# A fused graph-convolution and expert kernel: the start of the first layer rearranged

## The diff under test

The seven small inputs of the first layer and the identity matrix come packed in one array and in one transfer on ScalarE's queue; the identity leaves the table, which is loaded after the first two units. ScalarE takes a square root of a constant at its start. TensorE multiplies a matrix of ones sixteen times before its first transposes; nothing reads these products. The order of the first units' instructions is another on ScalarE, VectorE and TensorE, and the waits are adapted. GpSimd's two long instructions on W1 become 16 of one expert each, and its instructions on b2 become 28 of one pair each.

```diff
-T_IDENT = 0
-T_TRI = T_IDENT + P
+T_TRI = 0
+F_IDENT = 0
+F_WG = F_IDENT + P
...
+F_W = F_BREL + 1
+F_COLS = F_W + 2 * P
+WARM = 16
...
+def first_layer(Wg, bg, gamma, beta, b_rel, W_rel, W_root):
+    columns = [np.eye(P), Wg, np.tile(bg, (P, 1)), gamma[:, None], beta[:, None], b_rel[:, None], W_rel, W_root]
+    return np.concatenate([np.asarray(v, np.float32) for v in columns], axis=1)
...
 # SP queue
-            load(0, lambda: sp.dma_start(tab[:, :], table).then_inc(s_tab, 16))
-            for n in range(1, LOADS):
-                load(n)
-            sp.dma_start(tok_ids[:, :], ids).then_inc(s_ids_in, 16)
+            load(0)
+            load(1)
+            sp.dma_start(tab[:, :], table).then_inc(s_tab, 16)
+            load(2, lambda: sp.dma_start(tok_ids[:, :], ids).then_inc(s_ids_in, 16))
+            load(3)
...
 # GpSimd
-            pool.tensor_copy(w1_hl[:, :, 0], experts[:, :, 0:HID]).then_inc(s_b2, 1)
-            pool.wait_ge(s_b2, 1)
-            pool.tensor_tensor(w1_hl[:, :, 1], experts[:, :, 0:HID], w1_hl[:, :, 0].bitcast(F32), ALU.subtract)\
-                .then_inc(s_b2, 1)
+            for e in range(E):
+                pool.tensor_copy(w1_hl[:, e, 0], experts[:, e, 0:HID]).then_inc(s_part, 1)
+            for e in range(E):
+                pool.wait_ge(s_part, e + 1)
+                last = pool.tensor_tensor(w1_hl[:, e, 1], experts[:, e, 0:HID], w1_hl[:, e, 0].bitcast(F32), ALU.subtract)
+            last.then_inc(s_b2, 2)
             pool.wait_ge(s_b2_in, 16)
-            g = 0
-            for a in range(E - 1):
-                n = E - 1 - a
-                last = pool.tensor_tensor(b2_pair[:, g:g + n], b2b[:, a:a + 1].to_broadcast([P, n, P]),
-                                          b2b[:, a + 1:E], ALU.add)
-                g += n
+            for g, (a, b) in enumerate(PAIRS):
+                last = pool.tensor_tensor(b2_pair[:, g], b2b[:, a], b2b[:, b], ALU.add)
             last.then_inc(s_b2, 1)
...
 # ScalarE (seven transfers leave, one comes)
-            act.dma_start(w_in[:, 0], W_rel).then_inc(s_w_in, 16)
...
+            act.dma_start(first_in[:, :], first).then_inc(s_first, 16)
...
             act.wait_ge(s_ready, 4)
+            act.activation(sqrt_warm[:, :], eps1[:, :], ACT.Sqrt)
             for n in range(UNITS + 1):
                 if n >= 1:
                     normed(n - 1)
+                if n == 2:
+                    adj_transposed(1)
                 if n < UNITS:
                     stds1(n)
...
-                if n < UNITS:
+                if n == 1:
+                    adj_transposed(0)
+                if 2 <= n < UNITS:
                     adj_transposed(n)
...
 # VectorE, in slot(n)
+                if n == 0:
+                    fold_weights()
                 if n < UNITS:
                     rstds1(n)
...
                 if n == 0:
-                    setup()
-                    fold_weights()
+                    fold_root()
                 if n == 1:
                     fold_constants()
+                    rank_tables()
...
 # TensorE
             def products(n):
                 if n == 0:
-                    pe.wait_ge(s_setup, SETUP)
-                    pe.wait_ge(s_const, CONSTS)
+                    pe.wait_ge(s_setup, 3)
+                    pe.wait_ge(s_const, 1)
...
-            pe.wait_ge(s_tab, 16)
+            pe.wait_ge(s_ready, 1)
+            for _ in range(WARM):
+                pe.matmul(bank7[:, 0], ones[:, :], ones[:, None, :].to_broadcast([P, UB, P]), start=True, stop=True)
+            pe.wait_ge(s_first, 16)
             adj_transposes(0)
-            pe.wait_ge(s_ready, 6)
-            pe.wait_ge(s_setup, 6)
-            pe.matmul(ps_r, ones_row[:, :], base_row[:, :, :], start=True, stop=False, skip_group_check=True)
-            pe.wait_ge(s_wg, 16)
-            pe.matmul(ps_wg, center[:, :], wg_in[:, :], start=True, stop=True)
...
+            pe.wait_ge(s_setup, 2)
+            pe.matmul(ps_wg, center[:, :], wg_in, start=True, stop=True)
...
+                if n == 4:
+                    pe.wait_ge(s_ready, 6)
+                    pe.wait_ge(s_setup, SETUP)
+                    pe.matmul(ps_r, ones_row[:, :], base_row[:, :, :], start=True, stop=False, skip_group_check=True)
                 z_transposes(n - 1)
...
+                if n == 1:
+                    products(0)
                 if n < UNITS:
                     adj_transposes(n)
-                products(n - 1)
+                if n >= 2:
+                    products(n - 1)
```

More of the change, by code:

```diff
@@ L81 @@
 T_COLS = T_ROW + CJ + 1
+F_IDENT = 0
+F_WG = F_IDENT + P
+F_BG = F_WG + E
+F_GAM = F_BG + E
+F_BET = F_GAM + 1
+F_BREL = F_BET + 1
+F_W = F_BREL + 1
+F_COLS = F_W + 2 * P
+WARM = 16
 NARROW_SLICES = [slice(EARLY + 2, EARLY + 2 + 3 * (LATE_WIDE // 2), 3), slice(CHUNKS - NARROW + LATE_WIDE // 2, CHUNKS)]
@@ L97, in constants @@
     t = np.zeros((P, T_COLS), np.float32)
-    t[:, T_IDENT:T_IDENT + P] = np.eye(P)
     t[:, T_TRI:T_TRI + P] = np.triu(np.ones((P, P)), 1)
@@ L135, in scattered, with build @@
     return 16 * sum(tiles(i) for i in range(c % OUTBUFS, c, OUTBUFS))
-def build(nc, x, adj, W_rel, b_rel, W_root, gamma, beta, Wg, bg, W1, b1, W2, b2, table, ids, pad, out):
+def build(nc, x, adj, W1, b1, W2, b2, first, table, ids, pad, out):
     rows_dram = nc.dram_tensor("rows_by_group", [NG * REGION, ROW], F32, kind="Internal").ap()
@@ L152, in build @@
         tab = sb("tab", [P, T_COLS])
-        ident = tab[:, T_IDENT:T_IDENT + P]
+        first_in = sb("first_in", [P, F_COLS])
+        ident = first_in[:, F_IDENT:F_IDENT + P]
+        wg_in, bgb = first_in[:, F_WG:F_WG + E], first_in[:, F_BG:F_BG + E]
+        gam, bet, brel = (first_in[:, i:i + 1] for i in (F_GAM, F_BET, F_BREL))
+        w_in = first_in[:, F_W:F_COLS].rearrange("p (w c) -> p w c", w=2)
         tok_ids = sb("tok_ids", [P, GRAPHS], U32)
@@ L163, in build @@
         base_row = sb("base_row", [1, 2 * UB, NG])
-        w_in = sb("w_in", [P, 2, P])
         w_prod = sb("w_prod", [P, GW])
@@ L168, in build @@
         center = sb("center", [P, P])
-        gam = sb("gam", [P, 1])
-        bet = sb("bet", [P, 1])
         bet_mat = sb("bet_mat", [P, P])
-        brel = sb("brel", [P, 1])
         const_rel = sb("const_rel", [P, P])
         const_root = sb("const_root", [P, 1])
-        wg_in = sb("wg_in", [P, E])
-        bgb = sb("bgb", [P, E])
         w1_hl = sb("w1_hl", [P, E, 2, HID], F32R)
@@ L240, in build @@
         pair_at = sb("pair_at", [P, 1])
+        sqrt_warm = sb("sqrt_warm", [P, 1])
         gelu_warm = sb("gelu_warm", [P, 1])
@@ L297, in build @@
         s_tab = sem("tables_in")
[L298 to L301, removed]
+        s_first = sem("identity_and_first_layer_in")
+        s_part = sem("w1_high_part_step")
         s_w1 = sem("expert_w1_in")
@@ L643, in _, with fold_weights, fold_root, rank_tables @@
         def _(dve):
-            def setup():
+            def fold_weights():
+                dve.wait_ge(s_first, 16)
+                dve.tensor_scalar(center[:, :], ident, -1.0 / P, None, ALU.add).then_inc(s_setup, 1)
+                dve.tensor_copy(bet_mat[:, :], bet.to_broadcast([P, P])).then_inc(s_setup, 1)
+                dve.tensor_scalar(w_prod[:, E:GW], w_in[:, 0], gam, None, ALU.mult).then_inc(s_setup, 1)
+            def fold_root():
+                dve.tensor_scalar(w_root[:, :], w_in[:, 1], gam, None, ALU.mult).then_inc(s_setup, 1)
+                dve.tensor_copy(w_back[:, E:GW], ident).then_inc(s_setup, 1)
+            def rank_tables():
                 dve.wait_ge(s_tab, 16)
@@ L647, in setup @@
                     .then_inc(s_setup, 1)
-                dve.tensor_scalar(center[:, :], ident, -1.0 / P, None, ALU.add).then_inc(s_setup, 1)
-                dve.tensor_copy(w_back[:, E:GW], ident).then_inc(s_setup, 1)
                 dve.tensor_copy(tri[:, :], tab[:, T_TRI:T_TRI + P]).then_inc(s_setup, 1)
@@ L652, in setup @@
                     .then_inc(s_setup, 1)
[L654 to L659, removed]
             def fold_constants():
@@ L666, in fold_constants @@
                 dve.tensor_copy(const_rel[:, :], ps_cb).then_inc(s_const, 1)
-                dve.wait_ge(s_small, 32)
-                dve.tensor_tensor(const_root[:, :], ps_cr, brel[:, :], ALU.add).then_inc(s_const, 1)
+                dve.tensor_tensor(const_root[:, :], ps_cr, brel, ALU.add).then_inc(s_const, 1)
             w_bc = tab[:, None, T_W:T_W + E].to_broadcast([P, PB, E])
@@ L747, in top2 @@
                 dve.wait_ge(s_rstd2, 2 * pair + 2)
-                if pair == 0:
-                    dve.wait_ge(s_small, 32)
                 dve.tensor_tensor(gx[:, :, :].rearrange("p (t b) e -> p t b e", t=2), row[:, r:r + 2, :, 0:E],
@@ L1222, in root @@
                 pe.wait_ge(s_zT, n + 1)
+                if n == 0:
+                    pe.wait_ge(s_setup, 5)
+                    pe.wait_ge(s_const, CONSTS)
                 if n >= 1:
@@ L1316, in down @@
```

(20 more changed lines are left out.)

## The program it belongs to

```python
x = x + gnn(layernorm(x), adj)       # gnn(x): h = layer_norm(x) * gamma + beta
                                     #   x + relu((adj @ h) @ W_rel + b_rel + h @ W_root)
x = x + ffn(layernorm(x))            # ffn(x): top 2 of x @ Wg + bg;
                                     #   sum over the two of gelu(x @ W1[e] + b1[e]) @ W2[e] + b2[e]
```

## The kernel as it stood

| what | value |
|---|---|
| median of 3 runs | 472.23 us |
| profiled execution / its span | 472.05 us / 470.1 us |
| busy: TensorE / VectorE / ScalarE / GpSimd | 94% / 80% / 77% / 63% |
| chain that ended last, by engine | PE 61%, DVE 30%, issue 4% |
| 0 to 8 us: PE busy, DVE busy, DMA share | 1.09 us (from 6.4 us on), 1.91 us, 0.68 |
| 8 to 12 us: PE busy, DVE busy, DMA share | 3.71 us, 2.16 us, 1.01 |
| 24 to 28 us: PE busy, DVE busy, DMA share | 3.98 us, 4.00 us, 0.69 |
| 230 to 460 us: PE busy, DVE busy | 230.0 us, 170.0 us |

### Profiler output for the unedited kernel

One profiled execution on the slowest core, in us unless ns is written; L12 is line 12 of the kernel. 1 busy time (PEld: TensorE's weight loads), 2 busy tenths in 40 slices (PEclk: granted clock), 3 DMA queues, 4 the chain that ended last, 5 costly groups with the idle time before them and its releaser, 6 DMA issues.

```text
span 470.1 us, 12980 instructions
## 1 busy us (share of the span) xinstructions
PE 442.9 (94%) x3750; PEld 419.4 (89%) x3750; DVE 374.8 (80%) x1541; ACT 360.6 (77%) x981; POOL 296.9 (63%) x303
## 2 busy tenths in 40 slices
PE   3999999999999989989999999999999999999992
PEld 3878888888888778888999999999999999999992
DVE  3699999999999978989977777777776776786761
ACT  3878778788877778866777878878878788788771
POOL 0664777777777675357777777565556565565563
PEclk9999999999999999999999999999999999999998
DMA  7954676667545341222232222222222222122100
GB/s 221 319 138 137 208 219 209 189 198 215 157 143 159 95 125 42 60 77 78 86 95 84 88 77 82 73 78 71 64 77 86 56 83 74 56 81 66 47 35 0
DMA packets 66902, 52.22 MB, mean 111 GB/s; under 512 B 10681, under 2 KB 62531, under 8 KB 66833
## 3 DMA queue, kind: packets, MB, share of 16 engines
q1 hardware_dynamic: 56736, 34.19, 26.1%
q0 software_dynamic: 9088, 17.07, 10.2%
q10 hardware_dynamic: 1008, 0.14, 0.2%
HBM read 30.53 MB, written 22.66 MB: 113 GB/s over the span
## 4 chain that ended last, share of the span: by engine, by line
PE 61%; DVE 30%; issue 4%; ACT 1%; DMA 1%; DVEq 1%; POOL 1%; POOLq 0%; ACTq 0%
PE bank L1313 26%; PE bank L1299 17%; DVE row L710 7%; PE bank L1294 5%; DVE pr L680 3%; PE bank L1275 3%; PE bank L1217 3%; DVE st L687 3%; DVE st L718 3%; PE bank L1198 2%; DVE onehot L854 1%; PE bank L1253 1%; DVE row L725 1%; PE bank L1242 1%; PE bank L1250 1%
## 5 line engine op out<-in xcount | busy, mean ns | idle before, releaser
L491 POOL DMA_INDIRECT out_rows<-x_adj,out_ids x156 | 155.4, 996 | 89.0 <-DVE x_adj L1041 49.0
L586 ACT ACTIVATE gT<-bank,wbuf 128x256 f32<-128x256 f32 (+1 forms) x368 | 132.2, 442 | 54.5 <-PE bank L1299 38.7
L482 POOL DMA_INDIRECT rows_by_group<-row,pos x128 | 126.0, 984 | 63.2 <-issue 39.6
L1313 PE MATMUL bank<-wbuf,gT 128*128 128x128 f32 x1248 | 154.3, 275 | 0.4 <-ACT gT L586 0.4
L1313 PEld LDWEIGHTS bank<-wbuf,gT 128*128 128x128 f32 x1248 | 146.8, 192 | 0.9 <-ACT gT L586 0.6
L1299 PE MATMUL bank<-xsT,w1buf 128*128 128x256 f32 x768 | 106.0, 286 | 0.5 <-issue 0.5
L1299 PEld LDWEIGHTS bank<-xsT,w1buf 128*128 128x128 f32 x768 | 94.6, 188 | 1.0 <-issue 0.7
L1032 DVE TENSOR_TENSOR xsT<-bank,xsT 128x256 fp32r<-128x256 f32 x64 | 27.0, 422 | 42.2 <-ACT xsT L575 41.8
L521 ACT ACTIVATE gz<-x_adj,bias,rstd 128x128 f32<-128x128 f32 x128 | 52.4, 481 | 0.6 <-DVE bias L700 0.6
L1041 DVE TENSOR_TENSOR x_adj<-bank,xb 128x256 f32<-128x256 f32 (+1 forms) x92 | 35.2, 382 | 18.6 <-issue 14.5
L988 DVE TENSOR_SCALAR xs<-rows 128x128 f32<-128x128 f32 x156 | 48.5, 354 | 0.3 <-issue 0.3
(11 more groups left out here) (147 smaller groups left out, 652.4 us busy)
## 6 DMA issues: line engine op xcount, KB each, us to landing
rows<-rows_by_group SPq DMA_DIRECT2D x64, 132.0 KB
x_adj<-in_x SPq DMA_DIRECT2D x32, 256.0 KB, 3.8
x_adj<-in_adj SPq DMA_DIRECT2D x32, 256.0 KB, 3.8
rows_by_group<-pad_rows SPq DMA_DIRECT2D x14, 264.0 KB
out_rows<-x_adj,out_ids POOLq DMA_INDIRECT x156, 2.3
rows_by_group<-row,pos POOLq DMA_INDIRECT x128, 2.6
rows<-rows_by_group SPq DMA_DIRECT2D x28, 66.0 KB
experts<-in_L_ffn_W SPq DMA_DIRECT2D x1, 1024.0 KB, 6.1
```

The lines of the kernel that those rows point to most:

```text
L482: pool.indirect_dma_start(rows_dram, bass.IndirectOffsetOnAxis(ap=pos[:, pair % 4, g:g + 1], axis=0), row[:, r, b, E:E + ROW], None).then_ ...
L491: pool.indirect_dma_start(out, bass.IndirectOffsetOnAxis(ap=out_ids[:, c % IDBUFS, j:j + 1], axis=0), ob[:, m, j], None, bounds_check=TOKE ...
L586: last = act.activation(gT[:, t, s, h, 0:size], ps_h[t][s][:, h, 0:size], ACT.Gelu, bias=wbuf[:, m, s, PACK - HT + h:PACK - HT + h + 1])
L1313: last = pe.matmul(ps_y[t][:, j], gT[:, t, s, h, j * P:(j + 1) * P], wbuf[:, m, s, HID + h * P:HID + (h + 1) * P], start=s + h == 0, stop= ...
```

## On the chip

The kernel now needs 1.4% more time.

The changed kernel takes 478.62 us (median of 4 runs, 478.03 to 478.91) against 472.19 us for the kernel before in the same series: ratio 1.0137, 95% interval 1.012 to 1.0153. The forecast was 466.0 us.

A forecast was written before the change was run, and what follows sets the result against it. The prediction took VectorE to bound the graph stage from about 20 us, and much later TensorE the expert stage. 472.2 - 4.2 (start) - 2.0 (shorter VectorE waits) gave 466.0 us, range 463.0 to 469.0.

The forecast's parts named there:

- With short instructions each wait is a fraction of that: VectorE beside GpSimd's additions: a tiny instruction's 2.06 us wait shrinks to a fraction, though there are more waits.
- The 2 us of shorter waits: Second gain, on VectorE beside GpSimd's additions: of some 3.8 us of waits, 2 counted as won.
- over VectorE from about 20 us: Graph stage: VectorE is the bound from about 20 us, after the first unit's chain through four engines.
- The start, 4.2 us: First unit's chain: table load, base-row matmul, second unit's transposes and TensorE's low pace sum to 4.4 us; 4.2 counted.
- The table load: Start of the first unit's chain: the load of 1.28 us moves ahead of the first data.
- 1.15 was counted: First unit's eight product matmuls: 2.08 us falls to 0.93 if idle products bring TensorE to full pace; 1.15 us won.
- Time won at the start should arrive at the end: Whole kernel: the chain of waits runs from graph to expert stage, so the start's gain arrives nearly whole.
- The way to the slower side: GpSimd's 44 short instructions collide more, costing 5 us; late weights and idle products cancel the start's gain: 475 us; slower: 0.04.

## Afterwards

### Why the prediction was wrong

The main cause of the outcome: GpSimd's 28 short additions on b2, issued back to back, held one small VectorE instruction (the bias of unit 4, with both inputs in SBUF) for 11.46 us, until the last of them had ended. With a semaphore wait between the additions, and nothing else changed, the kernel took 468.04 us in place of 478.62, and no bias took more than 0.47 us. What in the wait lets VectorE in is not shown.

- **"With short instructions each wait is a fraction of that": this step failed.** It read the trace as a queue in which VectorE gets its turn at the end of whatever GpSimd instruction is running; so it was in the kernel before, where a small instruction took 2.06 us beside an addition of 2.10. From this the forecast took 2 us of gain. Measured was a single wait of 11.46 us. With the short GpSimd instructions put alone into the old kernel, the time went from 471.82 to 480.16 us, 8.3 us of loss.
- **Rule and measurement.** The Trainium skill, "SBUF — State Buffer", section "Who interferes with whom", states that a VectorE instruction with two SBUF inputs contends with a GpSimd instruction that reads SBUF, and, of VectorE's two-port modes, that whoever issues first gets the port pair which the two engines share "for the whole instruction". Which instructions were held by the short additions agrees: the bias, with two SBUF inputs, was; row instructions with an input in PSUM ran through them at their usual 1.1 us when the short instructions stood in the old kernel. The length doesn't agree, if the second statement is taken for two SBUF inputs too: the wait would end with one addition, 0.45 us, and it took 11.46; the measurement decides. Beside long GpSimd instructions a copy of 128x4 elements with one SBUF input was held as well: 0.97 us in the old kernel, in place of 0.16.
- **Length or wait.** With additions of two pairs each, mostly 0.72 us long and without waits, VectorE was held just as well, for 9.18 us (476.97 us in all), while the subtractions of about that length, with a wait ahead of each, let it in after one. So it isn't that a piece is as short as 0.45 us. What was tried with success is the wait. A visible gap isn't needed: the additions with waits stand about 0.09 us apart, but the subtractions, whose waits were satisfied before the first of them began, start every 0.64 us and take 0.68. Nor does every addition without a wait hold VectorE to the end of the run. In the old kernel it got in after single additions of 1.0 to 2.1 us (the first two lines: the bias behind one of 1.26 us, the copy behind one of 1.00). In the changed kernel with the long instructions put back, a product with two SBUF inputs (the third line; 0.21 us elsewhere) was held behind an addition of two pairs and had ended at 29.27 us, while the next and last addition ran from 29.15 to 29.60. Why some let VectorE in and others don't stays open.

```profile
27.48 1.23 DVE L700 SCALAR_TENSOR_TENSOR bias<-st,rstd 128x4 f32<-128x4 f32 x1
...
28.71 0.97 DVE L725 COPY row<-st 128x4 f32<-128x4 f32 x1
```

```profile
28.86 0.41 DVE L765 TENSOR_TENSOR g<-gx,first_in 128x64 f32<-128x64 f32 x1
```

- **A possible reason, not shown.** The Trainium skill, "GPSIMD Engine Reference", section "Instruction dispatch", says that GpSimd's cores begin the next instruction each on its own, without waiting for each other, which could leave no moment between short ones in which all are off the port that VectorE needs. No run here shows the single cores, and this alone doesn't tell the additions that let VectorE in from those that didn't.
- **The 2 us of shorter waits were hardly there even without the hold.** With the waits between the additions, VectorE needed 16.82 us from its first row instruction (which adds the residual) to its first one-hot (with which it begins to place a pair of units), in the old kernel 17.29: half a microsecond less. Behind the short subtractions the bias, kappa and copy of one unit still took 0.47, 0.76 and 0.69 us in place of about 0.15 each, 1.5 us more in all; VectorE sat idle for 0.72 us until TensorE's products were there; and beside the additions its instructions with two SBUF inputs were slower (0.42 us in place of 0.22 for the scaled gates). The chain of waits of that kernel runs over TensorE until 24.6 us, and not over VectorE from about 20 us as the forecast had it, so shorter waits on VectorE before that point won little.
- **The start, 4.2 us: right within about half a microsecond.** The first row instruction stands at 16.49 us in place of 20.21, 3.7 us earlier, and that of unit 1 at 21.27 in place of 25.64, 4.4 earlier. The table load is over at 2.5 us; the first products take 1.17 us in place of 2.08, a gain of 0.91 where 1.15 was counted. The idle products end at 7.08 us, after the weights were there (VectorE reads them at 5.29), so the first transposes of adj wait for them; but the normalization, which the transposes of z need, runs until 8.02. With waits between the additions, the first row instruction stands at 16.64 us, 3.6 earlier than before, and the whole gain is 471.82 - 468.04 = 3.8 us.
- **"Time won at the start should arrive at the end": right, for the loss too.** In the changed kernel the first one-hot came 6.6 us later than before, and the span of the profiled execution grew by 6.9.
- **The way to the slower side was named, with a wrong mechanism.** It supposed many small collisions and a start that wins nothing, and was given a chance of 0.04. The start did win, and one wait took it all back: between the rows of units 1 and 2 the changed kernel needs 15.34 us (36.61 - 21.27) and the old one 6.05, a loss of 9.3; up to the first one-hot another 1.6 us are lost while TensorE, idle from about 26.3 to 36.3 us, catches up at its lower clock (granted at 0.50, 1.2 GHz, from 29.9 to 40.1 us) and VectorE sits idle for 1.53 us behind its products. So -4.37 + 9.29 + 1.64 gives the 6.56.
- **Long instructions weren't the better choice either.** With GpSimd's long instructions put back into the changed kernel it took 470.49 us: 1.3 us of gain in place of 3.8. VectorE waited 5.3 us behind them on the chain, where the old kernel shows 3.8.

### What to carry to other kernels

In this kernel, breaking GpSimd's long additions into short ones shortened VectorE's longest waits only with a semaphore wait ahead of each piece: it cost GpSimd 3.6 us that it had to spare and gave the kernel 10.6 against the same pieces without waits. Of the 3.8 us by which that kernel beat the old one, 3.6 already stood at the first row instruction, so shorter waits brought little. Where an engine off the critical path gets many small instructions, ask not only how long one of them blocks a neighbour, but whether the neighbour gets a turn between two. In a profile this shows as a tiny instruction with an absurd duration whose end is the end of the other engine's whole run.

### What was not expected of the hardware

A VectorE instruction on 128x4 elements, 0.15 us long elsewhere, was held for 8.93, 9.18 and 11.46 us by three runs of back-to-back GpSimd additions of 0.45 to 0.73 us, while additions of up to 2.1 us held it for one instruction at a time. After TensorE had run dry at 26.3 us its granted clock fell to 0.50 at 29.9, and the matmuls from 36.3 us to about 40 still ran at the lower pace. In the old kernel the first products took 2.08 us in place of 0.93, though the profile's clock row shows 1.00 there. The row shows 1.00 where a trace holds no record of the clock, and the first record, at full clock, begins at 14.9 us in the old kernel and at 6.0 in the changed one. There the idle products, one every 0.43 us until then, come every 0.22: so early in a run, the length of like matmuls tells more than the clock row.
